# Key parts and the first four query stacks of feature attention made in the stage before it, and another order of ScalarE's copies and exps

### Which function is being tuned?

```python
# differential attention (pre-norm, 16 heads, two score sets per head)
p = softmax(causal(rotary(q) @ rotary(k).T))            # q0/k0 and q1/k1
attn = (p0 - lam * p1) @ v
attn = attn * rsqrt(mean(attn * attn) + EPS) * g * (1 - LAMBDA_INIT)
x = x + attn @ Wo

# feature attention: q = layernorm(x), k = v = ctx; 8 heads of 8 positions (D = C // H)
# the 256 features are the rows that attend: scores are 256 x 256 for each sequence and head
scores = einsum('bhdt,bhds->bhts', q, k) * 8 ** -0.5
x = x + selu(W applied to (softmax(scores) @ v))
```

### What was edited?

The splitting of context rows into key parts, all 16 tiles, moves into differential attention (a cast on ScalarE and three operations on GpSimd for each tile, five stores for each). So do normalising, splitting and storing of query tiles 0 to 3, in turns 6 to 9, and the loading of the first four query and key stacks. Four turns of the loop are unrolled for it. In differential attention ScalarE copies all turned probabilities before the first exp; VectorE normalises at the turn's start and scales before the second shift. In feature attention only query tiles from 4 on are normalised and split, from turn 1 on, and its layer norm stands in turn -1.

```diff
+class FeatureStacks:                     # shared by both stages: zeros, parts, q_stack, k_stack
+    def store(self, sp, name, tile, a, part): ...
+    def load_q(self, sp, tile, slot): ...
+    def load_k(self, sp, tile, slot): ...
-def differential_attention(core):
+def differential_attention(core, stacks):
+        first_ln = RowNorm(core, "first", scope, RING)
+        NORM_TURN = 6
         @block.sync
+            for g in range(0, TILES, RING):
+                sp.dma_start(context[:, g:g + RING], rows).then_inc(context_loaded, 16)
+            STORED = TILES - RING
+            with sp.Fori(0, STORED) as n:
+                store_keys(n)
+            for n in range(RING):
+                sp.wait_ge(q_split, n + 1)
+                for a in range(PARTS):
+                    stacks.store(sp, "q_parts", n, a, stacks.parts[:, n, a]).then_inc(q_stored, 16)
+            sp.wait_ge(k_stored, 16 * K_PARTS * STORED)
+            for n in range(RING):
+                sp.wait_ge(q_stored, 16 * PARTS * RING)
+                stacks.load_q(sp, n, n).then_inc(stacked, 16)
+                stacks.load_k(sp, n, n).then_inc(stacked, 16)
+            for n in range(STORED, TILES):
+                store_keys(n)
         @block.gpsimd
+            def split_keys(n):
+                pool.wait_ge(k_highs, n + 1)
+                nc.gpsimd.tensor_tensor(k_rest[:], context[:, n], k_parts[:, n, 0], ALU.subtract).then_inc(k_step, 1)
+                pool.wait_ge(k_step, 2 * n + 1)
+                nc.gpsimd.tensor_tensor(k_parts[:, n, 1], k_rest[:], stacks.zeros[:], ALU.add).then_inc(k_step, 1)
+                pool.wait_ge(k_step, 2 * n + 2)
+                nc.gpsimd.tensor_tensor(k_parts[:, n, 2], k_rest[:], k_parts[:, n, 1], ALU.subtract).then_inc(k_split, 1)
                 if valid(t):
                     pool.wait_ge(v_kept, t + 1)
+                    pool.wait_ge(k_split, t + 1)
...
+                if valid(t + 1):
+                    split_keys(t + 1)
+                for k in range(2):
+                    if at(t, NORM_TURN + 2 + k):
+                        split_queries(2 * k)
+                        split_queries(2 * k + 1)
         @block.scalar
                 if valid(t):
                     take_probsT(0)
-                if valid(t + 1):
-                    exponentials(0)
-                if valid(t):
                     take_probsT(1)
                 if valid(t - 1):
...
                     nc.scalar.activation(rms_inv[:], rms_log[:], ACT.Exp, scale=-0.5).then_inc(rms_ready, 1)
+                if valid(t + 1):
+                    exponentials(0)
                 if valid(t):
...
                 if valid(t + 1):
                     exponentials(1)
+                if valid(t + 1):
+                    nc.scalar.copy(k_parts[:, t + 1, 0], context[:, t + 1]).then_inc(k_highs, 1)
+                if at(t, NORM_TURN):
+                    first_ln.on_scalar(act)
+                if at(t, NORM_TURN + 1):
+                    for n in range(RING):
+                        act.wait_ge(q_rows_ready, n + 1)
+                        nc.scalar.copy(stacks.parts[:, n, 0], q_rows[:, n]).then_inc(q_highs, 1)
         @block.vector
+                if at(t, NORM_TURN + 1):
+                    dve.wait_ge(first_ln.ready, 1)
+                    nc.vector.tensor_scalar(first_ln.rstd[:], first_ln.rstd[:], C_HD ** -0.5, None, ALU.mult).then_inc(first_scaled, 1)
+                    dve.wait_ge(first_scaled, 1)
+                    for n in range(RING):
+                        first_ln.normalise(q_rows[:, n], n).then_inc(q_rows_ready, 1)
+                if valid(t + 3):
+                    if started(t, -2):
+                        dve.wait_ge(xT_psum, t + 3)
                     ln.normalise(xn[:], t + 3).then_inc(xn_ready, 1)
...
-                if valid(t + 1):
-                    shift(1)
                 if valid(t - 1):
                     dve.wait_ge(rms_ready, t)
                     nc.vector.tensor_tensor(by_head(scaled[:]), by_head(attn[:]), rms_inv[:, :, None].to_broadcast([P, D_HEADS, D_DV]),
                                             ALU.mult).then_inc(scaled_ready, 1)
-                if valid(t + 3) and not filling:
-                    ln.normalise(xn[:], t + 3).then_inc(xn_ready, 1)
+                if valid(t + 1):
+                    shift(1)
...
+                if at(t, NORM_TURN):
+                    dve.wait_ge(stats_done, RING)
+                    first_ln.on_vector(dve)
-def feature_attention(core):
+def feature_attention(core, stacks):
         @block.sync
-                if valid(t + 2):
+                if valid(t + 2) and started(t, 2):
                     load(t, ring(2), rounds(2))
-                if valid(t + 3):
-                    store(t, ring(3), all_parts[:FIRST_STORES])
+                if valid(t + 3) and started(t, 1):
+                    store(t, ring(3))
                 if valid(t + 1):
                     max_to_stack(t + 1, ring(1), 0)
-                if valid(t + 3):
-                    store(t, ring(3), all_parts[FIRST_STORES:])
         @block.vector
-            ln.on_vector(dve)
-            dve.wait_ge(ln.ready, 1)
-            nc.vector.tensor_scalar(ln.rstd[:], ln.rstd[:], C_HD ** -0.5, None, ALU.mult).then_inc(scaled_rstd, 1)
-            dve.wait_ge(scaled_rstd, 1)
-            ln.normalise(rows[:], 0).then_inc(rows_ready, 1)
...
-                if valid(t + 3) and started(t, -2):
-                    dve.wait_ge(split_done, t + 3)
+                if isinstance(t, int) and t == 0:
+                    dve.wait_ge(ln.ready, 1)
+                    nc.vector.tensor_scalar(ln.rstd[:], ln.rstd[:], C_HD ** -0.5, None, ALU.mult).then_inc(scaled_rstd, 1)
+                    dve.wait_ge(scaled_rstd, 1)
+                if valid(t + 3) and started(t, 1):
+                    dve.wait_ge(split_done, t)
                     ln.normalise(rows[:], t + 3).then_inc(rows_ready, 1)
...
+                        if isinstance(t, int) and t == -1 and (b, g) == (1, 1):
+                            ln.on_vector(dve)
         @block.scalar
-                nc.scalar.copy(parts[:, slot, kind, 0], source)   # rows and context of each tile
+                nc.scalar.copy(parts[:, slot, 0], rows[:])        # rows of tiles 4 to 15
         @block.gpsimd
-                if valid(t + 3):
+                if valid(t + 3) and started(t, 1):
                     split(t + 3, ring(3))                          # 3 operations a tile, before 6
```

More of the change, by code:

```diff
@@ L74, with __init__ @@
 class RowNorm:
-    def __init__(self, core, stage, scope):
+    def __init__(self, core, stage, scope, count=TILES):
         nc = core.nc
         sb = lambda name, shape: scope.enter_context(nc.sbuf_tensor(f"{stage}_{name}", shape, F32))
[L80 to L84, removed]
+        self.core, self.count = core, count
+        self.sum2, self.half = sb("sum2", [P, count]), sb("half", [P, count])
+        self.spread, self.mean = sb("spread", [P, count]), sb("mean", [P, count])
+        self.var, self.log_var = sb("var", [P, count]), sb("log_var", [P, count])
+        self.rstd = sb("rstd", [P, count])
         self.eps = sb("ln_eps", [P, 1])
@@ L143, in on_vector, with __init__, store, load_q @@
         dve.wait_ge(self.stats_done, TILES)
+C_HEADS, C_HD = 8, 8
+PARTS = 3
+STACK = PARTS * C_HD
+MAX_ROW = PARTS * STACK
+STACK_ROWS = MAX_ROW + PARTS
+K_PARTS = 2 * PARTS - 1
+RING = 4
+V_COLS = 32
+SELU_SCALE, SELU_ALPHA = 1.0507009873554805, 1.6732632423543772
+class FeatureStacks:
+    def __init__(self, core, scope):
+        sb = lambda name, shape, dt=F32: scope.enter_context(core.nc.sbuf_tensor(f"stacks_{name}", shape, dt))
+        self.dram = core.dram
+        self.zeros = sb("zeros", [P, E])
+        self.parts = sb("parts", [P, RING, PARTS, E], BF16)
+        self.q_stack = sb("q_stack", [P, RING, 2, C_HEADS, E], BF16)
+        self.k_stack = sb("k_stack", [P, RING, 2, C_HEADS, E], BF16)
+    def store(self, sp, name, tile, a, part):
+        to = self.dram[name].rearrange("(a d) g f -> a g d f", d=C_HD)[a, bass.ts(tile, 2 * C_HEADS)]
+        return sp.dma_start(to, part)
+    def load_q(self, sp, tile, slot):
+        of = self.dram["q_parts"][:, bass.ts(tile, 2 * C_HEADS), :].rearrange("r g f -> r (g f)")
+        return sp.dma_start(self.q_stack[0:PARTS * STACK, slot].rearrange("p b h f -> p (b h f)"),
+                            of[:, None].to_broadcast([STACK, PARTS, 2 * C_HEADS * E]))
+    def load_k(self, sp, tile, slot):
+        first = self.dram["k_parts"][0:STACK, bass.ts(tile, 2 * C_HEADS), :].rearrange("r g f -> r (g f)")
+        row = first.ap[0][0]
+        of = bass.AP(first.tensor, first.offset, [[row, STACK], [C_HD * row, PARTS], [1, 2 * C_HEADS * E]])
+        return sp.dma_start(self.k_stack[0:PARTS * STACK, slot].rearrange("p b h f -> p (b h f)"), of)
 D_HEADS, D_KV_HEADS, D_HD = 16, 8, 8
@@ L202, in differential_attention @@
```

(106 more changed lines are left out.)

26 lines of the change are left out of this document (9 added, 17 removed).

### What did one profiled run look like?

The page is one execution under the profiler, slowest core; times in us unless marked ns, Lnnn a source line. Parts: engine busy times, 40 slices in busy tenths (PEclk is TensorE's granted clock), DMA queues, the critical chain, the costliest instruction groups (busy, mean ns, idle before and its releaser), DMA issues. The chain is left out here.

```text
span 1474.7 us, 28031 instructions
## 1 busy us (share of the span) xinstructions
PE 1293.8 (88%) x9996; PEld 1040.3 (71%) x9996; DVE 984.3 (67%) x1866; ACT 716.6 (49%) x1487; POOL 426.6 (29%) x498
## 2 busy tenths in 40 slices
PE   4888987199999995689977999999999599999998
PEld 3666665045555554378956788787887599999998
DVE  4777676267777654669855777787776557655555
ACT  1555555047777773432015565656556245333332
POOL 1112120344444310056645332332323021112210
PEclk9999999569999998579988999999999799999999
DMA  3000000345445310010030000000000110010001
GB/s 107 1 0 0 0 0 1 79 106 140 108 121 131 98 35 7 26 70 1 0 112 24 6 7 4 7 4 7 7 4 1 44 43 23 22 36 30 2 1 58
DMA packets 49003, 54.31 MB, mean 37 GB/s; under 512 B 7365, under 2 KB 44837, under 8 KB 46245
## 3 DMA queue, kind: packets, MB, share of 16 engines
q1 hardware_dynamic: 48936, 53.41, 13.0%
HBM read 42.52 MB, written 10.49 MB: 36 GB/s over the span
## 5 line engine op out<-in xcount | busy, mean ns | idle before, releaser
L677 DVE TENSOR_REDUCE fa_neg_max<-psum 128x2 f32<-128x512 f32 x256 | 168.0, 689 | 66.4 <-PE psum L853 65.6
L737 ACT ACTIVATE fa_probs<-psum 128x1024 f32<-128x1024 f32 x128 | 130.4, 1019 | 43.9 <-PE psum L864 40.6
L1624 PE MATMUL psum<-mo_xT_high,mo_w_high 128*128 128x256 f32 x512 | 145.6, 284 | 3.8 <-DVE mo_w_low L2297 3.8
L1624 PE MATMUL psum<-mo_xT_low,mo_w_high 128*128 128x256 f32 x512 | 145.2, 284 | 0.0
L1624 PE MATMUL psum<-mo_xT_high,mo_w_low 128*128 128x256 f32 x512 | 144.6, 282 | 0.0
L853 PE MATMUL psum<-fa_k_stack,fa_q_stack 72*128 72x256 bf16 x512 | 106.6, 294 | 36.5 <-DMA fa_k_stack<-k_parts 35.3
L2252 ACT ACTIVATE mo_silu<-psum 128x256 f32<-128x256 f32 x128 | 49.2, 384 | 159.3 <-PE psum L1624 159.3
L2386 DVE TENSOR_TENSOR mo_mid<-mo_silu,psum 128x256 f32<-128x256 f32 x128 | 53.7, 419 | 96.6 <-ACT mo_silu L2252 96.4
L1624 PEld LDWEIGHTS psum<-mo_xT_high,mo_w_high 128*128 128x128 f32 x512 | 97.4, 190 | 4.2 <-DVE mo_w_low L2297 4.2
L853 PEld LDWEIGHTS psum<-fa_k_stack,fa_q_stack 72*128 72x128 bf16 x512 | 42.0, 102 | 79.5 <-DVE fa_neg_max L677 33.6
L1624 PEld LDWEIGHTS psum<-mo_xT_low,mo_w_high 128*128 128x128 f32 x512 | 97.5, 190 | 0.0
(11 more groups left out here) (400 smaller groups left out, 3655.5 us busy)
## 6 DMA issues: line engine op xcount, KB each, us to landing
fa_q_stack<-q_parts SPq DMA_DIRECT2D x16, 576.0 KB
fa_k_stack<-k_parts SPq DMA_DIRECT2D x16, 576.0 KB
k_parts<-fa_parts SPq DMA_DIRECT2D x80, 64.0 KB, 2.7
q_parts<-fa_parts SPq DMA_DIRECT2D x48, 64.0 KB, 5.3
x<-in_x SPq DMA_DIRECT2D x4, 512.0 KB, 5.6
fa_context<-in_ctx SPq DMA_DIRECT2D x16, 128.0 KB, 2.2
staged<-in_ga_w_q SPq DMA_DIRECT2D x1, 2048.0 KB, 10.3
ga_ctxT<-in_ctxT SPq DMA_DIRECT2D x16, 128.0 KB, 2.2
```

The lines of the kernel that those rows point to most:

```text
L677: nc.vector.tensor_reduce(neg_max[:, b, :, h], ps[:, h % 2, :].rearrange("p (q k) -> p q k", q=2), AX.X, ALU.max, negate=True).then_inc(ma ...
L737: nc.scalar.activation(probs[:, g].rearrange("p h k q -> p h (k q)"), ps[:, 2 + 2 * (g % 2):4 + 2 * (g % 2), :], ACT.Exp).then_inc(exp_don ...
L1624: done = nc.tensor.matmul(out, lhsT[i], rhs[j], start=start and k == 0, stop=stop and k == 2)
```

### How long did it take before?

| what | value |
| --- | --- |
| time, median of 3 runs (lowest to highest) | 1464.93 us (1462.18 to 1465.11) |
| the profiled execution: its own time, its span | 1476.43 us, 1474.7 us |
| busy over the span: PE, DVE, ACT, POOL | 1293.8, 984.3, 716.6, 426.6 us |
| 200 to 216 us, busy: PE, DVE, ACT, POOL | 14.15, 12.20, 8.29, 2.70 us |
| 270 to 290 us, busy: PE, DVE, ACT, POOL | 0.05, 3.98, 0.98, 11.69 us |
| 370 to 390 us, busy: PE, DVE, ACT, POOL | 18.59, 15.35, 15.90, 9.37 us |
| granted TensorE clock, 256 to 260, 262 to 318, 318 to 320, 320 to 332 us | 1.00, 0.50, 0.86, 1.00 |
| DMA, 290 to 310 us | 114 GB/s, share 0.45 |

### Did it help?

The kernel now needs 3.4% less time.

The changed kernel takes 1414.3 us (median of 4 runs, 1412.13 to 1417.73) against 1465.02 us: 50.7 us less, a ratio of 0.966 with a 95% interval of 0.9638 to 0.9683. The forecast was 1427 us, with a range of 1415 to 1438 us that misses the measured median by 0.7 us.

The account below looks back on a forecast made before the run. After feature attention's start, TensorE was taken to set the pace there, VectorE during its first 14 us. The terms 26.5 - 0.5 + 11 - 3 + 4 = 38 us took 1464.9 to 1427 us, range 1415 to 1438.

Parts of the forecast that it names:

- The main cause: the start of feature attention: Start of feature attention: with four stacks made earlier, the first scoring matmul comes at about 263.3 instead of 289.95, minus 26.5 us.
- ScalarE's order in differential attention: Differential attention: copies ahead of an exp of 1.06 us gain about 0.9 us a turn, minus 11 us over 13 turns.
- The price of the moved work there: Differential attention: four query tiles cost VectorE about 3 us once; added casts and splits fit gaps of ScalarE and GpSimd.
- The first turns of feature attention: First tile merely shifted, clock at 0.50 again; normalisation in VectorE's first turn plus 1.5 us, first maximum row minus 1 us.
- The steady turns of feature attention: Five of eight stores go; a third of TensorE's 7.0 and 5.0 us waits for stack transfers comes back, minus 4 us.
- The way to the other side: Differential attention: VectorE waits out GpSimd's splits, a turn grows 2.7 us, 13 turns add 35 us, 1473 us; slower: chance 0.03.

### Why was the prediction right in its direction and its main cause, and too small in its size?

The change makes feature attention's key parts, its first four query tiles and its first four stacks during differential attention, and there lets ScalarE copy the turned probabilities ahead of an exp. The forecast was 1427 us, 38 us less than 1464.9; measured were 1414.3 us, 50.7 us less.

**The main cause: the start of feature attention. Right.** Forecast were 26.5 us from making the first stacks earlier. In the traces the time from the last row statistics of the first stage to the first scoring matmul fell from 29.0 to 1.9 us, that is 27.1 us, more than half of the gain. In a kernel with the new orders of ScalarE and VectorE but without the early stacks it stayed at 28.8 us, so the early stacks are what closed it. They were in place; nothing waited for them. That "nothing else runs" in this gap holds for TensorE alone: GpSimd was busy 11.69 of the 20 us from 270 to 290, splitting the first two tiles and clearing the values tile.

**ScalarE's order in differential attention. Right, and the effect of the orders too small.** Forecast were 0.9 us of a turn, 11 us in all, from moving an exp of 1.06 us behind the copies that the head matmul waits for. With the exp put back in front alone, a turn went from 13.31 to 14.27 us, 0.96 us, and the head matmul's wait from 0.43 to 1.37 us. VectorE's new order, which the forecast left out of its sum, goes with the remaining 0.20 us: the two orders alone, in the kernel before, gave the same turn of 13.31 us from 14.47, and the last key product of the stage started 15.0 us earlier.

**The price of the moved work there. Too high.** Forecast were 3 us for the four query tiles, and nothing for the rest. The turn that normalises them took 15.37 us instead of about 13.3, that is 2.1 us, and the last key product of the stage started 1.4 us later than with the orders alone. So it started 13.6 us earlier than before, where the forecast had a net 8. The drain behind it then took 31.2 us instead of 29.2, so that the stage became 11.6 us shorter; part of that is the clock, since another execution of the same first stage drained in 28.4 us, with the clock at 1.00 from 224 to 228 us where it was 0.57 here.

**The first turns of feature attention. The step that missed most.** The forecast took them as merely shifted, with the clock at 0.50 as before, and 0.5 us longer (1.5 us for the normalisation, less 1 us for the first maximum row). From the first scoring matmul to the values copy of tile 3 they took 55.2 instead of 61.0 us, 5.8 us less. TensorE's busy time for the same 433 matmuls fell from 56.4 to 53.5 us, and its idle time from 4.6 to 1.7 us, so each holds about half. The busy time goes with the clock: it was at 0.50 (1.2 GHz) in both, but it rose to full speed (2.4 GHz) about 21 us after the first scoring matmul, where it had taken 29 us. TensorE was busy 12.10 us from 251 to 265 this time, and 10.53 us from 290 to 304 before. The idle time that went was waits for the second tile's stack, for the split maxima and for the maximum rows. What made the clock rise sooner was not tested. With the old feature attention behind the new orders these turns took 62.1 us.

**The steady turns of feature attention. The mis-sized term.** Forecast were 4 us, as a third of TensorE's waits of 7.0 and 5.0 us for two transfers. The twelve turns from tile 3 to tile 15 lost 8.9 us: 175.2 us, against 184.2 us in a trace whose feature attention is the old one. The step that failed is "of which I expect a third back": in these two traces the two waits fell from 9.7 to 2.4 us, three quarters of them, and TensorE's busy time by 1.8 us. The forecast named only the five stores of eight as what goes. Putting five stores a tile back brought 2.7 us; putting back the cast and the three GpSimd operations on the context brought 4.2 us; with both the turns took 184.6 us, the whole difference. The wait for the maximum rows came back with the stores (4.5 us over the twelve turns), and both waits with the two together (9.1 us). How the cast and the splits lengthen the waits is not shown; a likely reading is that each turn is a loop from the maximum rows to the stack's load to the next turn's scores, which either piece lengthens. Whether the cast or the GpSimd operations matter more was not tried.

**The way to the other side. It happened, where it cost little.** The rival was that VectorE's SBUF operations wait out GpSimd's, so that the scaled rows fall behind the key product and a turn grows by 2.7 us. In the changed kernel the scaled rows got in ahead of the key product, but the small clamp behind them did not: it took 1.87 us instead of 0.17. With the clamp moved ahead a turn fell from 13.31 to 12.80 us, so this cost about 0.5 us of a turn. With the exp put back in front, the scaled rows themselves did fall behind the key product and took 1.64 us instead of 0.42, and even then a turn was 14.27 us, below the 14.47 of before.

The parts measured are 11.6 + 27.1 + 5.8 + 8.9 + 0.8 = 54.2 us, from traces of single executions (the 8.9 from a third one); the medians differ by 50.7. Against the forecast's 38 us the 16.2 us more are 6.3 in the first turns, 4.9 in the steady turns, 3.6 in differential attention, 0.6 in the gap and 0.8 behind feature attention. The kernels' times scatter by several us, chiefly by where TensorE's clock is low. From the values copy of tile 15 to the end, executions of kernels whose code is the same there took about 930 to 937 us.

### What carries over to other kernels?

When a stage begins with a chain of transfers during which TensorE stands still, count the whole stretch to the first matmul of the stage, and look for idle engines in the stage before: in this kernel the same work cost only 1.4 us there. Work that leaves a pipelined stage can pay even where the engine that loses it was not the busiest: here one cast, three GpSimd operations and five stores a tile were worth about 9 us over twelve turns. Before guessing what share of a wait comes back, list all the work that leaves, not the transfers alone: of 9.7 us of TensorE's waits three quarters went. When two operations change order on an engine, read what each of them releases in the same turn, and what runs beside it at its new place.

### What did the runs show of the hardware?

**A small VectorE operation can wait out a large GpSimd one.** The clamp reads and writes 128x16 f32 in SBUF. Started 0.18 us after the key product it took 1.87 us and ended within 0.05 us of the product's end (98.51 and 98.47 us); ahead of it, it took 0.18 us. The shift, which reads its scores from PSUM, ran beside the key product in 1.22 us, its usual length. In the kernel before, the clamp started just ahead of the key product (0.17 us), and the scaling came behind the shift, while the product was still running; it took 1.00 us, against 0.42 us now:

```profile
145.04 0.17 DVE L357 TENSOR_SCALAR da_top<-da_top 128x16 f32<-128x16 f32 x1
145.20 1.90 POOL L258 TENSOR_TENSOR da_keys<-da_rot,da_head_mask 128x1024 f32<-128x1024 f32 x1 [11.56 <-DVE da_rot L386]
...
146.38 1.00 DVE L391 TENSOR_TENSOR da_scaled<-da_attn,da_rms_inv 128x256 f32<-128x256 f32 x1
```

The Trainium skill (SBUF — State Buffer, "SBUF: two separate sides") describes the port pair that VectorE and GpSimd share as an exclusive lock, held for the whole instruction, and these numbers agree with it.

**TensorE waits longer for a small transfer where more large ones are issued around it.** TensorE's wait for the maximum rows, transfers of 12 KB issued on the same queue as the stores of 64 KB, was 5.8 us over twelve turns with all the old work, 4.5 us with five stores a tile put back, and 0.6, 1.6 and 2.0 us in three traces with three stores a tile. The cast and the splits put back without a store gave 2.4 us. The Trainium skill (DMA: Bandwidth & Descriptors, "Queues, rings and completion order") says that each DMA engine consumes the descriptors of a ring in order, which fits; no run here separated the order in the queue from the load on the engines.

**The clock had fallen before the stages' boundary.** With the shorter gap the granted clock was still 0.50 when scoring started. It fell during the drain of the first stage, after TensorE had been busy 0.86 of the 4 us from 242 to 246; before the change it was at 1.00 until 260 us. The fall came before the gap, so closing the gap did not prevent it. It also lengthened the drain: the last two row statistics lie 5.56 us apart here, and 4.37 us in the kernel before and in an execution of the same first stage where the clock fell some 2 us later. Full speed came back at 272 us, after TensorE had been busy without a break from 264 on:

```profile
242.00:246.00 4.00, 0.86 (x5) 0.40 (x3) 2.87 (x9) 0.94 (x3) 0.00 (x0) 0.85 0.00 0
246.00:250.00 4.00, 2.42 (x6) 1.17 (x4) 0.85 (x2) 0.37 (x1) 0.00 (x0) 0.50 0.00 0
...
270.00:272.00 2.00, 2.00 (x18) 0.60 (x16) 0.72 (x2) 1.02 (x1) 0.63 (x3) 0.50 0.03 8
272.00:274.00 2.00, 2.00 (x28) 1.11 (x24) 1.35 (x2) 0.93 (x1) 0.25 (x2) 0.97 0.00 0
```

These are stretches of the kernel after: window, its length, busy time of PE, PE's weight loads, DVE, ACT and POOL, then the granted clock, the DMA share and GB/s.
